# Signs of the FFN weights made inside the FFN's first pass instead of beside attention, with several reordered loads and transposes

## The edit

It has these parts.

- Signs: the side program is gone. Each chunk of the FFN weight is fetched into one of two buffers in the weight area, ScalarE writes its signs straight into the buffer that TensorE reads (four buffers in the first pass of the FFN, blocks 0 and 1), four steps after the last use of the buffer's former chunk; the signs are also stored to DRAM, and only the passes of blocks 2 and 3 read them back.
- Attention: six query buffers instead of four, fetched five heads ahead instead of three; the store of a head's result is issued three items later; the start is at step 806 instead of 802; the norms of blocks 0/1 are turned at steps 794 and 799 instead of 786 and 790, those of blocks 2/3 at 1420 and 1428 instead of 1292 and 1300.
- Start: transposes of tile t+1 stand ahead of the last quarter of tile t's matmuls, and a quarter's matmuls wait only for that quarter's copy.
- LN2/LN3: the attention output is fetched before x, the first tile's work starts 36 units after instead of 26, and `in_scale` leaves 3 steps instead of 2 between pairs.
- Output scales: converted to bf16 in DRAM once, then loaded by ScalarE's queue.

```diff
     ys = scr("ys", [1024, E], BF16)
+    ocb = scr("ocb", [8, 128, 512], BF16)
...
     wsg = [al(f"wsg{i}", [128, 4096], FP8, offset=W0 + i * 4 * K) for i in range(8)]
-    sgw = [al(f"sgw{i}", [128, 4096], BF16, offset=K1 + i * 8 * K) for i in range(3)]
-    sgo = [al(f"sgo{i}", [128, 4096], FP8, offset=K1 + (24 + 4 * i) * K) for i in range(2)]
+    sgw = [al(f"sgw{i}", [128, 4096], BF16, offset=W0 + (16 + 8 * i) * K) for i in range(2)]
...
-    qb = [al(f"qb{i}", [128, 512], BF16, offset=R1 + i * K) for i in range(4)]
+    qb = [al(f"qb{i}", [128, 512], BF16, offset=R1 + n * K) for i, n in enumerate((0, 1, 2, 3, 16, 17))]
...
     qsu = [al(f"qsu{i}", [128, 512], BF16, offset=R1 + (18 + i) * K) for i in range(6)]
-    rec = [al(f"rec{i}", [128, 4], F32, offset=R1 + (16 + i) * K) for i in range(2)]
+    rec = [al(f"rec{i}", [128, 4], F32, offset=R1 + 31 * K + 544 + 32 * i) for i in range(2)]
...
             xt_ready[tb] = latest(xt_ready[tb], [ev])
-            xt_tile[t] = xt_ready[tb]
+            xt_tile[t, c] = [ev]
...
+    def eight(g):
+        return 0 if g < F_FIRST + 8 else (g - F_FIRST + 1) % 2
...
             return wsl[slot(g, c)]
-        return wsg[(g - F_FIRST) % 2 * 4 + c]
+        return wsg[eight(g) * 4 + c]
...
             i = groups[g][1]
-            w_tok[g, c] = load("gpsimd", chunk(g, c)[:, :].bitcast(BF16), wfs[i, c], f"ws{(g - F_FIRST) % 2 * 4 + c}",
+            w_tok[g, c] = load("gpsimd", chunk(g, c)[:, :].bitcast(BF16), wfs[i, c], f"ws{eight(g) * 4 + c}",
...
-        if g >= F_FIRST:
+        if g >= F_FIRST + 8:
...
                 w_load(g + 2, c, free)
+        elif g >= F_FIRST:
+            s8_free[c] = free
+            n = (g - F_FIRST) * 4 + c + 4
+            if n < 32:
+                at(step[0] + 4, lambda: sg_make(n))
+            else:
+                w_load(F_FIRST + 9, c, free + s8_kept[c])
         elif g == F_FIRST - 1:
-            q = 2 * slot(g, c)
-            for n in (q, q + 1):
-                w_load(F_FIRST + n // 4, n % 4, free)
+            if slot(g, c) >= 2:
+                sg_load(slot(g, c) - 2, free)
+            else:
+                for d in (2 * slot(g, c), 2 * slot(g, c) + 1):
+                    s8_free[d] = free
+                    at(step[0] + (2 if d == 0 else 8 if d == 1 else 10 if d == 2 else 17), lambda d=d: sg_make(d))
...
     sg_tok = {}
-    def signs():
...
+    sg_in = {}
+    sg_made = [None, None]
+    s8_free = [[] for _ in range(4)]
+    s8_kept = [[] for _ in range(4)]
+    def sg_load(n, free):
+        sg_in[n] = load("gpsimd", sgw[n % 2][:, :], wffn[n // 4, n % 4], f"sgw{n % 2}", free)
+    def sg_make(n):
+        c = n % 4
+        a = None
+        for q in range(4):
+            cs = slice(q * 1024, (q + 1) * 1024)
+            a = act(f_sign8(wsg[c][:, cs], sgw[n % 2][:, cs]), [sg_in[n]] + s8_free[c] + s8_kept[c])
+        w_tok[F_FIRST + n // 4, c] = a
+        sg_made[n % 2] = a
+        if n + 2 < 32:
+            sg_load(n + 2, [a])
+        else:
+            for d in (2 * (n % 2), 2 * (n % 2) + 1):
+                w_load(F_FIRST + 8, d, [a])
+        t = load("scalar", wfs[n // 4, c], wsg[c][:, :].bitcast(BF16), f"sgo{c}", [a])
+        sg_tok[n // 4, c] = t
+        s8_kept[c] = [t]
...
             b = bs[j]
-            if c == 0 and before:
-                before(tb * 4 + j)
+            if before:
+                before(tb * 4 + j, c)
...
                 if q == 0:
-                    w = [w_tok[g, c]] + (xt_tile[tb * 4 + j] if kind == "v" else a_tok[kind, tb][c])
+                    w = [w_tok[g, c]] + (xt_tile[tb * 4 + j, c] if kind == "v" else a_tok[kind, tb][c])
...
         if k < len(heads):
-            n = k % 4
+            n = k % len(qb)
...
         if lo == 0:
-            for k in range(3):
+            for k in range(5):
...
         norm = {}
+        cur = [0]
...
             k, tb, h, kc, j = it
-            qn = k % 4
+            qn = k % len(qb)
             if kc == 0:
-                q_load(k + 3)
+                q_load(k + 5)
...
             b.free = [ev]
+            todo.setdefault(cur[0] + 3, []).append(lambda: stored(tb, h, n, ev))
+        def stored(tb, h, n, ev):
...
         while n < len(items) or todo:
+            cur[0] = n
...
         cst["i"] = load("gpsimd", ics[:, :], ics_in[:, :], "ci", r1_over[0])
+        cst["o"] = load("gpsimd", ocb[:, :, :], ocs_in[:, :, :], "co")
...
                     toks[g] = [v]
-                yield 2
+                yield 3
...
     def ln23_side(tbs):
+        ln23_o(tbs[0] * 4)
         ln23_x(tbs[0] * 4)
-        ln23_o(tbs[0] * 4)
-        yield 26
+        yield 36
...
         n = g % 2
-        ocs_tok[n] = load("gpsimd", ocs[n][:, :], ocs_in[groups[g][1]], f"co{n}", ocs_free[n])
+        ocs_tok[n] = load("scalar", ocs[n][:, :], ocb[groups[g][1]], f"co{n}", [cst["o"]] + ocs_free[n])
...
     run(ln1_front(0))
-    def next_tile(t):
-        if t + 3 < 8:
-            ln1_load(t + 3)
-        if t == 2:
-            for c in range(2):
-                w_load(1, c, [])
-        run(ln1_back(t, "aaaa"))
-        if t + 1 < 8:
-            run(ln1_front(t + 1))
+    run(ln1_back(0, "aaaa"))
+    run(ln1_front(1))
+    def next_tile(t, c):
+        if c == 0:
+            if t + 3 < 8:
+                ln1_load(t + 3)
+            if t == 2:
+                for d in range(2):
+                    w_load(1, d, [])
+        if c == 3 and t + 1 < 8:
+            run(ln1_back(t + 1, "aaaa"))
+            if t + 2 < 8:
+                run(ln1_front(t + 2))
...
         kv_over[1] = p.now("sT", "sV")
+        ones_in(1)
...
         Side("ln1e", ln1_b4(), 738, 798, 4 * 4 + 2 * 6 + 4),
-        Side("signs", signs(), 802, 1262, 33),
-        Side("att0", attention(0, 64), 802, 1512, att_total((0, 1))),
+        Side("att0", attention(0, 64), 806, 1512, att_total((0, 1))),
         Side("att1", attention(64, 128), 1538, 2040, att_total((2, 3))),
-        Side("ln23a", ln23_side((0, 1)), 2058, 2540, 26 + 8 * T23 + 64),
-        Side("ln23b", ln23_side((2, 3)), 2568, 3050, 26 + 8 * T23 + 64),
+        Side("ln23a", ln23_side((0, 1)), 2058, 2540, 36 + 8 * T23 + 96),
+        Side("ln23b", ln23_side((2, 3)), 2568, 3050, 36 + 8 * T23 + 96),
...
     at(783, lambda: widest(0))
-    at(786, turned_norms)
-    at(790, lambda: (spread_norms(0), bound(0), bound(1)))
-    at(1284, flush_norms)
-    at(1285, lambda: widest(1))
-    at(1292, turned_norms)
-    at(1300, lambda: spread_norms(1))
+    at(794, turned_norms)
+    at(799, lambda: (spread_norms(0), bound(0), bound(1)))
+    at(1412, flush_norms)
+    at(1413, lambda: widest(1))
+    at(1420, turned_norms)
+    at(1428, lambda: (spread_norms(1), bound(2), bound(3)))
...
     at(1537, lambda: load_at(1, xuse["x", 3]))
-    at(1414, lambda: (bound(2), bound(3)))
...
```

## The program it belongs to

```python
x = x + _layernorm(_L0_attn_ref(_layernorm(x), w_in, w_out))      # LN1, QKV, rope, causal softmax, out projection, LN2
x = x + _layernorm(_L0_ffn_ref(_layernorm(x), weight, bias, ...)) # LN3, FFN, LN4

# _L0_ffn_ref
routing   = softmax(xf @ gate_w.T)                # 8 experts
in_scale  = routing @ in_channel_scale
out_scale = routing @ out_channel_scale
out = xf * in_scale @ sign(weight).T * out_scale + bias
```

## Where the time went without the edit

| what | value |
|---|---|
| the profiled execution's own time, and its span | 4072.01 us, 4070.4 us |
| spans of the 8 cores | 4031.5 to 4070.4 us |
| TensorE busy | 3828.6 us (94%) |
| ScalarE busy, of that the 128 sign instructions | 1424.2 us (35%), 134.2 us |
| VectorE busy | 1615.9 us (40%) |
| chain that ended last | PE 78%, DMA 13%, DVE 4%, ACT 3%, issue 2% |
| 800 to 1400 us: TensorE busy, and its matmuls per 100 us | 533.9 of 600 us; 554, 530, 564, 597, 559, 558 |
| the same stretch: ScalarE busy, granted clock | 50% ; 0.92, 0.90, 0.95, 0.98, 0.95, 0.95 |
| 3100 to 3500 us (FFN, first pass): TensorE and ScalarE busy | 386.3 and 102.2 of 400 us |
| 2700 to 2800 us: TensorE busy, granted clock | 82.0 us, 0.91 |
| chunk of the FFN weight (`sgw<-wffn`, x32): issue to landing, median | 19.5 us |
| chunk of signs (`wsg<-wfs`, x96): issue to landing, median | 6.2 us |

### Profiler output for the unedited kernel

The page is one execution under the profiler, slowest core; times in us unless marked ns, Lnnn a source line. Parts: engine busy times, 40 slices in busy tenths (PEclk is TensorE's granted clock), DMA queues, the critical chain, the costliest instruction groups (busy, mean ns, idle before and its releaser), DMA issues.

```text
span 4070.4 us, 62416 instructions; the slowest of 8 cores (4031.5 to 4070.4 us)
## 1 busy us (share of the span) xinstructions
PE 3828.6 (94%) x22924; PEld 1898.4 (47%) x22924; DVE 1615.9 (40%) x3134; ACT 1424.2 (35%) x2293; POOL 183.8 (5%) x350
## 2 busy tenths in 40 slices
PE   5999999888889999999999999998999999999997
PEld 2444444444444455555555555443444434344433
DVE  4244444654434442122211111235434666634444
ACT  2111111144545433366666666221222212111222
POOL 0000000000000000000000000000000000000110
PEclk8999999998999999999999999999999999999999
DMA  9345655688897734633322233875854535269984
GB/s 233 68 88 109 122 100 124 129 164 172 183 181 161 157 76 78 159 76 76 74 61 59 67 66 102 219 170 150 199 137 162 174 110 175 91 184 245 266 254 166
DMA packets 193257, 568.61 MB, mean 140 GB/s; under 512 B 21696, under 2 KB 99648, under 8 KB 164288
## 3 DMA queue, kind: packets, MB, share of 16 engines
q0 software_dynamic: 49824, 271.93, 35.7%
q1 hardware_dynamic: 116640, 252.82, 19.6%
q10 hardware_dynamic: 26496, 39.86, 3.0%
HBM read 626.72 MB, written 142.61 MB: 189 GB/s over the span
## 4 chain that ended last, share of the span: by engine, by line
PE 78%; DMA 13%; DVE 4%; ACT 3%; issue 2%; SPq 0%; POOL 0%; DVEq 0%; ACTq 0%; POOLq 0%
PE ps L29 76%; DMA qb<-Qs 3%; DMA wfs<-sgo 3%; PE ps L33 2%; DMA o<-out2s 2%; ACT pt L37 1%; DMA x2s<-x 1%; DMA x<-xin 1%; DVE bn L77 1%; DMA ocs<-ocs_in 1%; DMA wsl<-wv 1%; DVE blk_r L53 1%; DVE x L61 1%; DMA yfc<-ys 0%; SPq L89 0%
## 5 line engine op out<-in xcount | busy, mean ns | idle before, releaser
L29 PE MATMUL ps<-wsl,blk_r 128*128 128x512 bf16 x5120 | 1230.1, 384 | 43.4 <-DMA wsl<-wv 19.8
L29 PE MATMUL ps<-blk_r,wsl 128*128 128x512 bf16 x5120 | 1191.1, 383 | 0.2 <-DMA wsl<-wqk 0.2
L37 ACT ACTIVATE pt<-ps,qmx 128x512 bf16<-128x512 f32 (+3 forms) x1280 | 762.7, 622 | 678.4 <-PE ps L29 669.1
L29 PEld LDWEIGHTS ps<-wsl,blk_r 128*128 128x128 bf16 x5120 | 481.3, 99 | 538.8 <-issue 78.0
L29 PEld LDWEIGHTS ps<-blk_r,wsl 128*128 128x128 bf16 x5120 | 484.9, 98 | 528.8 <-issue 21.0
L29 PE MATMUL ps<-qb,k_sb 128*128 128x512 bf16 (+3 forms) x1280 | 438.6, 348 | 73.9 <-ACT pt L37 37.3
L29 PE MATMUL ps<-wsg,blk_kv 128*128 128x512 fp8e4 x2048 | 460.9, 380 | 0.0
L29 PE MATMUL ps<-wsg,blk_r 128*128 128x512 fp8e4 x2048 | 450.0, 380 | 0.0
L53 DVE TENSOR_TENSOR pt<-pt,tri 128x128 bf16<-128x128 bf16 x512 | 113.9, 225 | 803.7 <-ACT pt L37 798.1
L29 PE MATMUL ps<-v_sb,pt 128*128 128x129 bf16 x4352 | 411.4, 221 | 0.0
L29 PEld LDWEIGHTS ps<-v_sb,pt 128*128 128x128 bf16 x4352 | 318.5, 98 | 131.7 <-issue 1.0
(11 more groups left out here) (93 smaller groups left out, 1999.6 us busy)
## 6 DMA issues: line engine op xcount, KB each, us to landing
wsl<-wqk POOLq DMA_DIRECT2D x80, 1024.0 KB, 11.6
x<-xin SPq DMA_DIRECT2D x128, 512.0 KB, 9.2
wsl<-wout POOLq DMA_DIRECT2D x64, 1024.0 KB, 9.4
wsg<-wfs POOLq DMA_DIRECT2D x96, 512.0 KB, 6.2
sgw<-wffn POOLq DMA_DIRECT2D x32, 1024.0 KB, 19.5
x2s<-x SPq DMA_DIRECT2D x64, 512.0 KB, 4.2
wsl<-wv POOLq DMA_DIRECT2D x16, 1024.0 KB, 10.3
qb<-Qs SPq DMA_DIRECT2D x128, 128.0 KB, 3.6
```

The costliest lines, as they stand in the source:

```text
L29: return lambda e: e.matmul(out, lhsT, rhs, start=start, stop=stop)
L37: return lambda e: e.activation(out, in_, func, bias=bias, scale=scale)
```

## Forecast, written ahead of the run

TensorE's fixed order of matmuls sets the end, with time above its work being idle time and reduced clock. Sum: 4062 - 55 (beside attention) - 59 (removed elsewhere) + 25 (signs in the FFN) = 3973 us, range 3925 to 4025.

## On the chip

Slower: a run takes 1.1% more time than it did.

The changed kernel took 4106.15 us (median of 3 runs, lowest 4097.67), against 4061.54 us before: ratio 1.0108, 95% interval 1.0085 to 1.013, so about 1% slower. On another chip the same two kernels gave 1.0031 (1.0005 to 1.0058), with lowest runs of 4082.31 and 4065.01 us. The profile kept of the first measurement is of a run of 4656.96 us, with TensorE's granted clock at 0.82 to 0.84 on all eight cores, so the profile after is that of the second measurement: 4082.32 us, span 4080.8 us. In the two runs behind the 4106 us the slowest core's mean granted clock was 0.968 and 0.970, and in the profiled run it is 0.976.

A forecast was written before the change was run, and what follows sets the result against it.

The forecast's parts named there:

- Beside attention: 800 to 1400 us, signs removed and queries prefetched deeper: 3362 matmuls at about 620 per 100 us, 55 us less.
- At the start and at the norms: Start: 12 us taken of the 19.6 us wait for ScalarE's copies; norms: 9 us of a 10.7 us wait.
- The first LN2 tile: Wait for the first LN2 tile, 15.0 us: 14 us taken as gain, plus about 4 us of clock.
- in_scale and the output scales: Waits removed: 11 us taken of in_scale's 15.4 us on VectorE, 9 us of the output scales' 9.2 us.
- The signs in the FFN pass: FFN's first pass: 128 sign instructions added on ScalarE cost 20 us over 32 chunks and 5 at the first.
- Both mechanisms that it named: FFN's first pass: ScalarE's sign instructions, 4.2 us per chunk, and its queue held by a chunk taking 19.5 us to land.
- The way to no change that was named: FFN's first pass: each sign waits for its load, TensorE too; 128 us for the 25, 4076 us; within 2% 0.40.

## Afterwards

### Why the prediction was wrong

The forecast was 3973 us, 2% faster; the kernel took 4106 us, 1% slower. The main cause is the FFN's first pass, of blocks 0 and 1. Fetching the float32 weight there crowds the other transfers of the pass: the fetches and stores of the LN2/LN3 side program, which runs in it for blocks 2 and 3, and the stores of the FFN's own result. The fixed order of instructions on VectorE and ScalarE passes each late transfer on to TensorE. The pass grew from 515.8 to 628.0 us (stage times here are medians of the eight cores in one profiled run), and without those weight loads it took 540.3 us.

**Beside attention: right way, too small.** The forecast took 55 us from counting matmuls per 100 us. Attention fell from 1720.3 to 1638.5 us, 81.8. Moving the signs away alone gave 79.9; the deeper prefetch of the queries and the later stores, with the signs left beside attention, gave nothing (9.8 us longer). The rate of 620 matmuls per 100 us, taken from a later stretch, was too low: the six slices from 800 to 1400 us now hold 3945, 657 for each.

**At the start and at the norms: near in sum, by other amounts.** 12 and 9 us were forecast; the first score came 18.9 us earlier. At the start TensorE's wait for ScalarE's copies went from 18.4 to 0 us, all of it, but the wait for the first layer norm's output, behind the loads of x, rose from 19.9 (the line below, core 6) to 27.4 (core 1):

```profile
PE ps L33 <- DVE xl L57: 19.9, 1, 19.9
```

The norms' wait gave 2.9 us (10.7 to 7.8) and not 9. That the sum comes near is partly luck.

**The first LN2 tile: failed.** The forecast removed the wait of 15.0 us for it and 4 us of clock. The wait fell to 8.5 us, but the stretch from the last score to the FFN grew by 9.5. The attention output is now fetched ahead of x, and on core 1 a piece of x landed 43 us after its issue; ScalarE stands at its first use of x with copies of the out projection's results (`o2b`) behind it. ScalarE's and then TensorE's waits in the changed kernel from 2450 to 2975 us, core 1:

```profile
ACT x L37 <- DMA x<-xin: 20.5, 4, 8.2
```

```profile
PE ps L29 <- ACT o2b L49: 26.4, 4, 11.9
```

Before, ScalarE has no such row. TensorE's wait for `o2b` was 2.4 us on core 6, 6 to 9 on the seven others, and is 11 to 26 now; core 1 has the most. Of its 26.4 us 13.9 are behind the late x, and 11.9 come at a later tile, where ScalarE stood 25.8 us for statistics of a late attention output. The order was not put back alone, and the new conversion of the output scales in DRAM is issued right behind these fetches, so this is the trace's reading and not an experiment's.

**in_scale and the output scales.** 11 us were taken for in_scale's longer spacing; TensorE's wait for VectorE there went from 15.4 to 18.1 us, and was 13.8 with the weight loads taken away, so the spacing gives little even in a quiet pass. The output scales' wait of 9.2 us on the slowest core did vanish, as forecast: on that core the stage with it (FFN, blocks 2 and 3) had taken 467.3 us and now takes 455.4. On the median core it got only 3.1 us shorter.

**The signs in the FFN pass: the step that failed.** The forecast added 25 us here, for ScalarE's sign instructions and for its standing in wait for a chunk; the pass grew by 112.2. The forecast checked that ScalarE had room and never asked what the added transfers do to the others: it put that term at nothing. Both mechanisms that it named are small. With ScalarE's sign work taken away from the fifth chunk on and the transfers kept, the pass took 621.5 us; with all of the work and all transfers kept, but the wait for the chunk taken away, 622.2 us. That is 6 us each, less than the cores of one run differ (617.2 to 632.4 us). With all but two of the weight loads taken away it took 540.3 us, with most stores of the signs taken away too 533.1.

How the loads cost 88 us is seen in the DMA view of the pass. Its first line is the busy share of the 16 DMA engines in 40 equal slices of the window, in tenths (9 is 90% or more); a queue's line ends with its share of the engines' time, an issue's line with the median us to landing. Before, core 6 (3064 to 3580 us):

```profile
DMA  8215570686316455611303383526366226300013
...
q1 hardware_dynamic: 19710, 50.46, 27.7%
q0 software_dynamic: 5911, 18.36, 12.6%
q10 hardware_dynamic: 1296, 2.36, 1.4%
...
x2s<-x SPq DMA_DIRECT2D x32, 512.0 KB, 3.3
o<-out2s SPq DMA_DIRECT2D x8, 1024.0 KB, 8.2
```

After, core 1 (2975 to 3602 us):

```profile
DMA  9986997299933787863591359778499913843013
...
q0 software_dynamic: 5328, 35.13, 32.3%
q1 hardware_dynamic: 19729, 50.47, 24.3%
q10 hardware_dynamic: 7056, 19.80, 9.5%
...
sgw<-wffn POOLq DMA_DIRECT2D x29, 1024.0 KB, 13.8
...
x2s<-x SPq DMA_DIRECT2D x32, 512.0 KB, 5.7
wfs<-wsg ACTq DMA_DIRECT2D x31, 512.0 KB, 10.3
o<-out2s SPq DMA_DIRECT2D x8, 1024.0 KB, 15.4
```

The three largest queues' packets took 66% of the engines' time instead of some 42%. The mean hides how this comes: 12 of the 40 slices are at 90% or more, where before none was, and without the weight loads none is either (40% in the mean, highest slice 80 to 90%). A fetch of 1 MB of the attention output (`o<-out2s`) lands after 15.4 us instead of 8.2, and after 7.4 without the loads. The Trainium skill, page "DMA: Bandwidth & Descriptors", section "Queues, rings and completion order", says that a DMA engine alternates between the queues that have work, one packet at a time. The trace agrees in so far as the same fetch took nearly twice as long with more work on the other queues; the packets' turns are in no view here, and what the queues, the engines and the memory each add to the delay was not separated.

VectorE meets these late transfers first. Its waits for them in the pass, before (core 6) and after (core 1):

```profile
DVE bn L77 <- DMA o<-out2s: 19.1, 5, 4.8
```

```profile
DVE bn L77 <- DMA o<-out2s: 50.3, 6, 15.3
...
DVE yst L53 <- DMA ys<-yst: 42.9, 5, 21.8
```

The last row is new: VectorE waits for the 128 KB stores of the FFN's result (`ys<-yst`) before it can write the next one. Without the weight loads it is gone again, and the wait for the fetch is 21.7 us. So the late fetch of the attention output is only one of at least two ways in which the transfers hold the pass up. The side program has one buffer for this fetch, before and after. One instance in the changed kernel's timeline, core 1 (start us, us, engine, what, and in brackets the idle time before it):

```profile
3122.70 1.11 SPq L89 DMA_DIRECT2D o<-out2s  x1
...
3148.33 0.69 DVE L53 TENSOR_TENSOR yst<-yt,bia 128x512 bf16<-128x512 f32 x1 [21.82 <-DMA ys<-yst]
...
3152.03 4.84 DVE L77 BATCH_NORM_STATS2 bn<-o 128x6 f32<-128x512 bf16 x8 [2.22 <-DMA o<-out2s]
...
3157.45 0.29 ACT L37 ACTIVATE mv<-mv,epsc 128x1 f32<-128x1 f32 x1 [26.84 <-DVE mv L81]
...
3160.67 1.05 ACT L49 CAST osb<-ps 128x512 bf16<-128x512 f32 x2
...
3161.86 0.61 PE L29 MATMUL ps<-ocs,rt 32*128 32x512 bf16 x2 [19.45 <-ACT osb L49]
```

And the row of the stretch between the fetch's issue and its first reader (busy us and count of TensorE, its weight loads, VectorE, ScalarE, GpSimd; granted clock, DMA share, GB/s):

```profile
3123.00:3152.00 29.00, 19.41 (x91) 8.45 (x89) 4.49 (x9) 5.87 (x9) 1.05 (x2) 0.87 0.95 240
```

The fetch is issued at 3122.70 us and its first reader starts 29 us later; the DMA engines are 95% busy in between. VectorE waits first for a store and then, 2.22 us more, for the fetch, which comes last. ScalarE has stood idle 26.84 us when the statistics are done, and the copy of the output scales (`osb`), which depends on none of this, comes after it in ScalarE's order, at 3160.67 us. TensorE needs the bank which that copy frees: 19.45 us, its longest wait of the pass. On core 1 TensorE's waits in this pass come to 105 us, against 22 us before on core 6; the rest of the 111 us by which the pass differs between these cores goes with the clock, 0.86 to 0.95 in the slices where TensorE idles.

The other 24 us of the 112 are not all explained: with every part of the change but the signs the pass was 9.4 us longer than before, the stores of the signs cost 7 us once the loads are gone, and 8 are left for ScalarE's sign work and for what differs between runs.

**The way to no change that was named** (each of the 32 signs waiting for its load, 4 us a chunk, 4076 us) came near the time but not by its mechanism: ScalarE's wait for the chunks was 9 to 22 us in all on the eight cores, and removing it gave back 6.

### What to carry to other kernels

Before transfers are moved into a stage, look at how soon the stage's own fetches and stores are needed after they are issued, and at how full the DMA engines get slice by slice, not only at the mean share of DMA and engine time that is free. Here a stage grew by a fifth when its mean went from 42% to 66%: 12 of 40 slices became full, and late transfers fed engines whose order was fixed. It follows from the instance above, though no run tested it, that an instruction that waits on such a fetch should not stand ahead of the copies that free TensorE's banks. When a load is turned round so that one of two late inputs comes first, ask what waits for the other.

### What the runs showed of the hardware that was not expected

- Loads of 1 MB that nobody waits for cost about as much as those that are waited for: the pass took 622.2 us with the wait removed and 628.0 us with it; without the loads 540.3 us.
- A 512 KB store of signs landed after 3.1 us with the weight loads gone and after 10.3 us beside them (medians, core 1).
- Taking 28 chunks of 4.2 us of sign work from ScalarE, some 110 us net of the small instructions left in their place, changed the pass by 6.5 us (621.5 against 628.0): instructions of 1 us fitted into its idle time nearly free, beside transfers that already held it up.
